# Banded attention unrolled over its query blocks, with its two score products in opposite row halves of TensorE

## What was changed

The loop over steps becomes straight code. Natural scores run two blocks ahead instead of one, and both score products work in eight units of two heads (one 512-wide bank each, three banks in rotation for each product). In a unit the natural products use one half of the rows and the transposed products the other half, interleaved. The maxima, as three bf16 parts, are written by two transfers per block into three further rows of the q stack, where rows of ones stand against them in k; the selection products are gone, and so are the window copies on DVE. The stacks are filled SBUF to SBUF, without the DRAM scratch and without the memsets over whole stacks on POOL. The input layer norm runs in three pieces, the output product tile by tile inside the steps, and 12 of the 16 tiles of the output norm before the last step ends. Bias handling moves into an extra row product. PE also runs identity products whose results nobody reads: 24 before the first natural scores, 24 before the first step, and 10 in front of steps 3, 6, 9 and 12.

```diff
-            def steps(eng, body):
-                body(0, 0)
-                with eng.Fori(0, (NS - 3) // 2) as i:
-                    body(2 * i + 1, 1)
-                    body(2 * i + 2, 0)
-                body(NS - 2, 1)
-                body(NS - 1, 0)
...
-                    for ch, (r0, r1) in enumerate(ROWS):
-                        sp.wait_ge(split_done, 2 * r1 // 512)
-                        for k, kept in part.items():
-                            sp.dma_start(scratch["hml".index(k), :, :, r0:r1].rearrange("w p n -> p w n"), kept[:, :, r0:r1]).then_inc(bounced[ch], 16)
-                        if ch >= 1:
-                            tiles_in(sp, ch - 1)
-                        sp.wait_ge(bounced[ch], 48)
-                        for which, (stack, terms, pad) in enumerate(((qs, TERMS_Q, 64), (ks, TERMS_K, P))):
-                            for n, k in enumerate(terms):
-                                rows = scratch["hml".index(k), which].rearrange("(j h r) n -> h r j n", j=NP, h=2)
-                                for half in range(2):
-                                    p0 = 64 * half + 8 * n
-                                    sp.dma_start(stack[p0:p0 + 8, :, pad + r0:pad + r1], rows[half][:, :, r0:r1]).then_inc(stacked[ch], 16)
...
-                    nc.gpsimd.memset(ks[:, :, :].rearrange("p j n -> p (j n)").bitcast(F32), 0.0)
-                    nc.gpsimd.memset(qs[:, :, :].rearrange("p j n -> p (j n)").bitcast(F32), ONE_ONE).then_inc(filled, 2)
...
+        head = lambda m, i: (m % 2, 2 * (m // 2) + i)
+        other = lambda m: m ^ 1
...
+                def stack(group, kind):
+                    r0, r1 = STACKS[group]
+                    sp.wait_ge({"h": hi_ready, "m": mid_ready, "l": low_ready}[kind], 2 * r1 // 512)
+                    for which, (dst, terms, pad) in enumerate(((qs, TERMS_Q, 64), (ks, TERMS_K, P))):
+                        for n, k in enumerate(terms):
+                            if k == kind:
+                                for half in range(2):
+                                    p0 = 64 * half + DH * n
+                                    sp.dma_start(dst[p0:p0 + DH, :, pad + r0:pad + r1], part[k][64 * half:64 * half + 64, which, r0:r1]).then_inc(stacked[group], 16)
+                for group in range(2):
+                    for kind in "hml":
+                        stack(group, kind)
+                sp.wait_ge(bias_ready, 6)
+                sp.dma_start(bias_rows[:, :], bias_parts[:, :, :].rearrange("a k n -> a (k n)")).then_inc(bias_in, 16)
+                for kind in "hml":
+                    stack(2, kind)
...
+                def maxima(w, m):
+                    n = nat_unit(w, m)
+                    if m == 0 and w >= 1:
+                        dve.wait_ge(mt_done, w)
+                    dve.wait_ge(sn_done, n + 1)
+                    r, j = head(other(m), 0)
+                    v.tensor_reduce(nm[:, r, 0, j:j + 2], psum[:, SN + n % 3, :].rearrange("p (i k) -> p i k", i=2), AX_X, ALU.max, negate=True).then_inc(sn_free, 1)
+                def parts(w):
+                    dve.wait_ge(sn_free, NU * w + NU)
+                    high = lambda k: nm[:, :, k, :].bitcast(BF16).rearrange("p r (h b) -> p r h b", b=2)[:, :, :, 1]
+                    v.tensor_tensor(nm[:, :, 1, :], nm[:, :, 0, :], high(0), ALU.subtract).then_inc(nch, 1)
+                    dve.wait_ge(nch, 2 * w + 1)
+                    v.tensor_tensor(nm[:, :, 2, :], nm[:, :, 1, :], high(1), ALU.subtract).then_inc(nch, 1)
...
+                def exps(w, m):
+                    n = NU * w + m
+                    act.wait_ge(st_done, n + 1)
+                    if w >= 1:
+                        act.wait_ge(pv_done, NG * (w - 1) + m // 2 + 1)
+                    nc.scalar.activation(e[:, m // 2, 2 * (m % 2):2 * (m % 2) + 2, :, :].rearrange("p h j q -> p (h j q)"), psum[:, ST + n % 3, :], ACT.Exp, scale=scale).then_inc(exp_done, 1)
+                def take_maxima(w):
+                    act.wait_ge(mt_done, w + 1)
+                    if w >= 2:
+                        act.wait_ge(nm_in[w % 2], 32 * (w // 2))
+                    nc.scalar.copy(m_t[:, w % 2, :], misc_bf).then_inc(mt_ready, 1)
+                    act.wait_ge(mt_ready, w + 1)
+                    for half in range(2):
+                        p0 = 64 * half + PARTS
+                        act.dma_start(qs[p0:p0 + 3, :, w * P:w * P + P], m_t[24 * half:24 * half + 24, w % 2, :]).then_inc(nm_in[w % 2], 16)
...
+                def keep_warm(n):
+                    for _ in range(n):
+                        nc.tensor.matmul(psum[:, 5, :].rearrange("p (k n) -> p k n", k=4), c["identb"][:, :], c["identb"][:, :].unsqueeze(1).broadcast_to([P, 4, P]), start=True, stop=True)
+                def keep_warm_st(s):
+                    n = NU * s
+                    pe.wait_ge(exp_done, n - 2)
+                    for _ in range(10):
+                        nc.tensor.matmul(psum[:, ST + n % 3, :].rearrange("p (k n) -> p k n", k=4), c["identb"][:, :], c["identb"][:, :].unsqueeze(1).broadcast_to([P, 4, P]), start=True, stop=True)
...
+                def open_natural(w, m):
+                    n = nat_unit(w, m)
+                    if m == 0:
+                        last_tile = min(w + 1, NT)
+                        for ch, (r0, r1) in enumerate(STACKS):
+                            if r0 < last_tile * P <= r1:
+                                pe.wait_ge(stacked[ch], 16 * 24)
+                    slot_free(pe, n)
+                    nc.tensor.matmul(psum[:, SN + n % 3, :].rearrange("p (i k) -> p i k", i=2), c["identb"][:, :], mask[:, :].unsqueeze(1).broadcast_to([P, 2, 2 * P]), start=True, stop=False)
+                def natural(w, m, i):
+                    n = nat_unit(w, m)
+                    r, j = head(other(m), i)
+                    rows = slice(64 * r, 64 * r + PARTS)
+                    return nc.tensor.matmul(psum[:, SN + n % 3, 256 * i:256 * i + 256], qs[rows, j, w * P:w * P + P], ks[rows, j, w * P:w * P + 2 * P], start=False, stop=(i == 1))
+                def open_transposed(w, m):
+                    n = NU * w + m
+                    if m == 0:
+                        pe.wait_ge(nm_in[w % 2], 32 * (w // 2 + 1))
+                    if n >= 3:
+                        pe.wait_ge(exp_done, n - 2)
+                def transposed(w, m, i, b):
+                    n = NU * w + m
+                    r, j = head(m, i)
+                    rows = slice(64 * r, 64 * r + PARTS + 3)
+                    return nc.tensor.matmul(psum[:, ST + n % 3, 256 * i + P * b:256 * i + P * b + P], ks[rows, j, (w + b) * P:(w + b) * P + P], qs[rows, j, w * P:w * P + P], start=True, stop=True)
+                def naturals(w, m):
+                    open_natural(w, m)
+                    natural(w, m, 0)
+                    natural(w, m, 1).then_inc(sn_done, 1)
+                def scores(s, m):
+                    open_transposed(s, m)
+                    if s + 2 < NW:
+                        open_natural(s + 2, m)
+                    for i in range(2):
+                        if s + 2 < NW:
+                            n = natural(s + 2, m, i)
+                        for b in range(2):
+                            t = transposed(s, m, i, b)
+                    t.then_inc(st_done, 1)
+                    if s + 2 < NW:
+                        n.then_inc(sn_done, 1)
+                def values(w, g):
+                    if g == 0 and w >= 1:
+                        pe.wait_ge(o_ready, w)
+                    pe.wait_ge(sel_done, NG * w + g + 1)
+                    for b in range(2):
+                        for k in range(GH):
+                            h = GH * g + 2 * (k % 2) + k // 2
+                            last = nc.tensor.matmul(psum[32 * k:32 * k + DH + 1, PV, P * g:P * g + P], v9[:, w + b, h, :], e[:, g, k, b, :], start=(b == 0), stop=(b == 1))
+                    last.then_inc(pv_done, 1)
...
+                def project(t):
+                    n = proj_unit(t)
+                    slot_free(pe, n)
+                    pe.wait_ge(at_ready, t + 2)
+                    col = 64 + P * t
+                    nc.tensor.matmul(psum[:, SN + n % 3, 0:P], ones[:, 0:P], bias_rows[:, :], start=True, stop=False)
+                    nc.tensor.matmul(psum[:, SN + n % 3, 0:P], a_t[:, col:col + P], wout[:, :], start=False, stop=True).then_inc(sn_done, 1)
...
+                pe.wait_ge(consts, 4)
+                keep_warm(WARM)
+                pe.wait_ge(pads, 1)
+                pe.wait_ge(rows_in, 96)
+                pe.wait_ge(bias_in, 16)
+                pe.wait_ge(pv_zeroed, 1)
+                for w in range(2):
+                    for m in range(NU):
+                        naturals(w, m)
+                    maxima_t(w)
+                keep_warm(WARM)
+                for s in range(NW):
+                    if s in (3, 6, 9, 12):
+                        keep_warm_st(s)
```

(24 more changed lines are left out.)

## The computation

```python
def attn(x):                       # x: layer-normed, 1 x 2048 x 128
    qkv = x @ Wqkv + bqkv
    q, k, v = heads(split(qkv))    # 16 heads of 8
    scores = einsum('bhid,bhjd->bhij', q, k) * 8 ** -0.5
    scores = where(abs(i - j) <= 64, scores, lowest)
    out = einsum('bhij,bhjd->bhid', softmax(scores), v)
    return out.reshape(1, 2048, 128) @ Wout + bout
x = x + layernorm(attn(layernorm(x)))
```

## Where the time went without the edit

| | us |
|---|---|
| median of 3 runs (lowest, highest) | 859.13 (853.25 to 862.61) |
| the profiled execution, its time and its span | 861.29, 859.5 |
| first score product of PE | 65.24 |
| first transfer of the next layer is issued | 291.88 |
| PE busy, share of the span | 660.1, 77% |
| DVE busy, share of the span | 525.7, 61% |
| ACT busy, share of the span | 344.9, 40% |

### Its profile

The page is one execution under the profiler, slowest core; times in us unless marked ns, Lnnn a source line. Parts: engine busy times, 40 slices in busy tenths (PEclk is TensorE's granted clock), DMA queues, the critical chain, the costliest instruction groups (busy, mean ns, idle before and its releaser), DMA issues. The chain is left out here.

```text
span 859.5 us, 18332 instructions
## 1 busy us (share of the span) xinstructions
PE 660.1 (77%) x7554; PEld 384.0 (45%) x7554; DVE 525.7 (61%) x1094; ACT 344.9 (40%) x522; POOL 359.2 (42%) x330
## 2 busy tenths in 40 slices
PE   0617888888888279976977498058998988999995
PEld 0302444444445179876876234023333344444442
DVE  8647667676664733342413667869999974406266
ACT  1421433444344573242414552346544536434320
POOL 9202444444444300000001253228999974966530
PEclk9967999999999559997977689669999999999998
DMA  3156552000000364000000640000000000000000
GB/s 76 37 107 108 89 72 32 0 0 0 0 0 2 111 199 100 3 4 2 4 4 5 261 112 0 0 1 0 0 1 0 0 1 1 1 0 1 12 13 25
DMA packets 17327, 29.76 MB, mean 35 GB/s; under 512 B 3248, under 2 KB 13168, under 8 KB 16240
## 3 DMA queue, kind: packets, MB, share of 16 engines
q1 hardware_dynamic: 17264, 28.87, 14.1%
HBM read 24.54 MB, written 4.19 MB: 33 GB/s over the span
## 5 line engine op out<-in xcount | busy, mean ns | idle before, releaser
L474 ACT ACTIVATE pr_exp<-at_psum 128x1024 f32<-128x1024 f32 x68 | 69.6, 1023 | 131.9 <-PE at_psum L559 131.9
L366 DVE TENSOR_REDUCE pr_neg_max<-at_psum 128x4 f32<-128x1024 f32 x68 | 83.2, 1225 | 49.8 <-PE at_psum L541 49.8
L316 POOL TENSOR_SCALAR_AFFINE_SELECT pr_exp<-pr_exp 128x512 f32<-128x512 f32 x68 | 47.1, 692 | 159.0 <-ACT pr_exp L474 159.0
L1493 POOL TENSOR_TENSOR all_phi_b<-all_phi_b,mo_work 128x512 f32<-128x512 f32 x56 | 71.1, 1269 | 43.3 <-ACT mo_work L1699 38.6
L749 POOL TENSOR_TENSOR all_x<-all_x,ff_x_blocks 128x512 f32<-128x512 f32 x3 | 3.8, 1263 | 173.0 <-ACT ff_x_blocks L940 173.0
L1514 PE MATMUL all_psum<-all_phi,mo_xt 128*128 128x512 f32 x128 | 67.1, 651 | 7.3 <-ACT mo_work L1681 5.6
L536 PE MATMUL at_psum<-band_mask,all_ident_bf 128*128 128x512 bf16 x136 | 43.1, 400 | 38.3 <-DVE pr_q_window L359 38.3
L1463 POOL TENSOR_TENSOR mo_work<-mo_work,mo_max 128x1024 f32<-128x1024 f32 x32 | 61.3, 1916 | 22.1 <-DVE mo_max L1755 22.1
L1547 PE MATMUL all_psum<-mo_xt,all_phi_centred 128*128 128x512 f32 x128 | 65.4, 591 | 0.0
L1600 PE MATMUL all_psum<-mo_work,mo_y_slots 128*128 128x512 f32 x128 | 62.5, 595 | 1.8 <-DVE mo_work L1803 1.8
L1699 ACT ACTIVATE mo_work<-all_psum 128x512 f32<-128x512 f32 x64 | 37.7, 601 | 60.6 <-PE all_psum L1547 60.6
(11 more groups left out here) (339 smaller groups left out, 1340.2 us busy)
## 6 DMA issues: line engine op xcount, KB each, us to landing
all_expert_w<-in_expert_w SPq DMA_DIRECT2D x1, 4096.0 KB, 18.3
ff_b_up<-in_b_up SPq DMA_DIRECT2D x1, 2048.0 KB, 10.2
ff_a_up<-in_a_up SPq DMA_DIRECT2D x1, 2048.0 KB, 16.1
ff_w_down<-in_w_down SPq DMA_DIRECT2D x2, 1024.0 KB, 20.5
at_q_stack<-parts_scratch SPq DMA_DIRECT2D x24, 64.0 KB
at_k_stack<-parts_scratch SPq DMA_DIRECT2D x24, 64.0 KB
at_q_stack<-parts_scratch SPq DMA_DIRECT2D x12, 128.0 KB
at_k_stack<-parts_scratch SPq DMA_DIRECT2D x12, 128.0 KB
```

Source lines behind the costliest of these rows:

```text
L316: nc.gpsimd.affine_select(out=e[:, g, :, 0, :], in_=e[:, g, :, 0, :], compare_op=ALU.is_ge, fill=0.0, base=0, pattern=[[0, GH], [-1, P]], ...
L366: nc.vector.tensor_reduce(negm[:, GH * g:GH * g + GH].rearrange("p (u r) -> p r u", r=2), psum[:, SN + 2 * (g % 2):SN + 2 * (g % 2) + 2, : ...
L474: nc.scalar.activation(e[:, g, :, :, :].rearrange("p h j q -> p (h j q)"), psum[:, ST:ST + 2, :].rearrange("p b n -> p (b n)"), ACT.Exp).t ...
L1493: nc.gpsimd.tensor_tensor(tot[:, ch % 2, :], first, ec[:, ch % 2, j, :], ALU.add).then_inc(added, 1)
```

## Measured

The edit hardly moved the run time (-0.41%).

The changed kernel took 855.59 us (median of 20 runs, 851.13 to 862.94) against 859.99 us, a ratio of 0.9959 with a 95% interval of 0.9939 to 0.9979: 0.4% less time, clear of noise, but within the 1% to which the forecast had given a chance of 0.05. The profiled execution has a span of 855.6 us. In it attention ends 4.3 us earlier, and the later layers, which are unchanged, take 568.0 us against 567.6.

A forecast was written before the change was run, and what follows sets the result against it. The prediction took attention's start to be bound by transfers and its loop by PE. Gains of 5 (start), 47 (loop) and 6 us (tail) made 58, less 7 for unseen waits, giving 808 us, range 788 to 836.

The forecast's parts named there:

- 7 kept back: Whole attention: 7 us taken off the summed gain of 58 us for waits between engines that the forecast did not see.
- Start near 48 us: Start of attention: without the bounce through DRAM, first natural scores begin near 48 us, some 15 us earlier.
- the 15 of the sum: Start of attention: some 15 us gained by earlier natural scores, of which 10 are given back before step 0.
- 17 us from there to step 0: Before step 0: two blocks of naturals and 24 idle products take about 17 us where one block took about 7.
- A step of 9.5 us: Loop: a step takes 9.5 us, PE still in front with one wait for the normalisation; before, 12.06 us.
- 2.4 us of selection products: Loop: the selection products go, taking 2.4 us of PE per step with them.
- The last two steps, forecast at 7.5 us: End of the loop: the two last steps take 7.5 us each, within 158 us for all steps against 205.
- Ten idle products at 2.1 us each time: Loop: the ten idle products cost about 2.1 us, four times.
- The tail, 6 us: Tail of attention: perhaps 6 us less, as most of the output norm moves into the steps.
- Half clock as the way to a slower kernel: PE, waiting more often, falls to half clock: step about 14 us, time near 885 us; chance of over 1% slower 0.07.

## Looking back

### Why the prediction was wrong

The forecast was 808 us, 51 less than before: the start and what precedes step 0 were to give 5 us, the 17 steps 47, the tail 6, less 7 kept back. Measured in the traces, the start and what precedes step 0 cost 12.0 us, the steps gave 10.9 and the tail 5.4. Attention so missed the forecast's sum of 58 us by 53.7: 36 in the steps and 17 before them.

- **The main cause of the small result** is that a step hardly got shorter, 11.05 us after 12.06: PE's own work in it fell by 1 us only, to 9.24 us, and its waits stayed. The other part is ahead of the steps: natural scores now begin 8.4 us earlier, but 28.33 us pass from there to step 0 where 7.95 passed. Two edits by themselves gave part of it back. With the wait for the bias row moved to its use, attention ended at 272.82 instead of 287.56 us and the kernel took 845.52 us instead of 855.59; with the ten idle products before every third step left out, 276.75 and 843.53 us.
- **Start near 48 us: wrong, 56.85 us.** The step that failed was to take the first group of stacks as the last thing that PE waits for. It waits for a bias row used only in step 3, whose transfer is issued at 50.76 us behind 48 others. With that wait moved, scores began at 42.51 us. (Against the 65.24 us of before, 48 would have been 17 us earlier, not the 15 of the sum.)
- **17 us from there to step 0: wrong, 28.33 us.** Two blocks of natural scores and 24 idle products fit into 17 us only near full clock. After 15.98 us of idle PE the clock is at 0.50; the two blocks took 20.25 us and the products 8.1. Even when the blocks followed PE work directly, only the first ran at 1.00 (42.51 to 49.09 us, 6.6 us); the second fell to 0.50 (9.7 us). PE was busy 17.85 of the 20.30 us of natural scores, the first 8.6 of them without a gap, and the clock stayed at 0.50; in the steps 142.75 of 167.80 us busy kept 1.00. The Trainium skill, "TensorE: Matmul & The Clock Gate", Part 1, says that "the default state is throttled, and activity releases the throttle". The fall in the idle time agrees; the 20.30 us at 0.50 with a busy PE do not follow from it. Leaving the 24 products out brought attention's end only 1.4 us forward, less than the 3.0 us by which natural scores began earlier in that execution by themselves: PE then waited 6.82 us for the first negated maxima, and step 0 began at 0.50.
- **A step of 9.5 us: wrong, and the largest term.** With the ten products counted apart I had 9.0 us for a plain step, (15 x 9.5 - 8.4) / 15; it took 11.05, and over 15 steps that is 31 us. The forecast took 2.4 us of selection products off PE's 10.2 us and so left 1.2 us for smaller units, the projection and all waits. PE's work alone came to 9.24 us. The selection products gave 2.2 us (0.54 us from start to start, four times; their busy time of 2.4 runs into the next group). The other score products of four heads went from 1.19 to 1.30 us in smaller units, 0.4 us per step. The output projection, 0.64 us per step, moved into PE's order. And PE's waits stayed at 1.7 us (1.9 before): two new ones, for the normalisation and for ACT's copy of the projected tile, took the place of the one for the window copies. These pieces are read from the traces; a run shows one part of them: having SP issue the transfers of the negated maxima gave back 0.31 us of a step, and no run brought a step to 9.0. The last two steps, forecast at 7.5 us, took 10.1 and 9.8 us, at 0.50. They have no natural scores, but the last step of the kernel before has none either and ran at 1.00, so the reason is open.
- **Ten idle products at 2.1 us each time: right, 2.15 us.** They do not hold the clock: without them it stayed at 1.00 through steps 0 to 14.
- **The tail, 6 us: right, 5.4 us.**
- **Half clock as the way to a slower kernel:** it came in part, before step 0 and in the last two steps, not in steps 0 to 14. It was closer than the busy share tells: with the mask product left out, an estimated 2.6 us less PE work per step, the granted clock in the steps stood between 0.50 and 0.84 and the kernel took 865.56 us. Why it also falls under natural scores alone is open; spreading them over both halves of the rows, which also made PE wait more, did not hold it (0.50 in the second block, 844.58 us).

### What to carry to other kernels

List what the first instruction of a long stretch waits for, and put each wait at its first use: a small transfer that is issued behind 48 others comes late (here it was issued at 50.76 us, and PE went on at 56.85). Price an engine's removed work by the stretch from start to start, and give a price of its own to every piece that the change moves into that engine's order, to smaller units and to each new wait. Try idle products for the clock with and without, in the place where they stand; and expect that taking work from PE can cost the clock what it saves, as leaving out the mask product did here.

### What was not expected of the hardware

The granted clock stood at 0.50 for 20.3 us in which PE was busy 17.85 us, and at 1.00 for 167.8 us with a slightly smaller share (142.75 us). Pauses of PE alone do not explain it: the first 8.6 us of the 20.3 had none. Removing some 2.6 us of PE work per step lowered the clock to between 0.50 and 0.84 and made plain steps up to 1.2 us longer.

Two transfers of 6 KB issued by ACT were there 14.5 us after their issue had ended while SP's stack transfers were under way (transfer engines busy 0.54 of the time). In the steps, with the transfer engines busy 0.02, the same transfers were there within 6.8 us: their issue ended at 153.98 us, and step 7 began at 160.77 us without a wait. The Trainium skill, "DMA: Bandwidth & Descriptors", section "Issuing engines are not separate DMA queues", says that transfers started by ScalarE, SyncE or GpSimd run on the same 16 engines and interleave. These waits agree; no run took the stack transfers away.
